# Two graph-attention layers: fp32 queries, a new order at the end of a layer, and one more tile per 16 groups fetched row by row on ScalarE's queue

## The diff under test

1. Queries stay fp32: the table of queries has one fp32 part, stored straight from the projected tile, and the steps that split them (in the prologue's chunks and in every item of layer 0) are gone. TensorE spreads a tile's queries with one fp32 matmul instead of three bf16 ones; the turned one-hot matrix is kept in fp32.
2. At the end of a layer the last group's messages are made before the node work that was interleaved with that group, its sums are added first, their division comes ahead of the second normalization of the item before, and the pass that split the last queries is gone.
3. Of every 16 groups the last tile of group 13 is fetched on ScalarE's DMA queue, row by row: in 13 of 16 groups ScalarE loads 9 or 10 row numbers into registers and issues as many DMAs of 512 bytes, between the widened one-hot matrix and the next copy of the turned one. GpSimd leaves that tile out. GpSimd's loop has 12 passes of four groups in its body instead of 6, ScalarE's has four instead of one.

```diff
-GATHER_PASSES = 6
+GATHER_PASSES = 12
...
 QUADS = ITERS // 4
+ACT_EVERY = 4 * RING
+ACT_USED_AT = 13
+ACT_PARTS = 13
+ACT_ROWS = [P * k // ACT_PARTS for k in range(ACT_PARTS + 1)]
 assert ITERS == 4 * QUADS + 1 and SP_TILES == 2 * QUADS and TILE_EVERY == 2 * RING
...
         kv_table = [nc.dram_tensor(f"kv_table{l}", (NP_, 2 * D), F32).ap() for l in range(L)]
-        q_table = [nc.dram_tensor(f"q_table{l}", (Q_ROWS, 3 * D), BF16).ap() for l in range(L)]
+        q_table = [nc.dram_tensor(f"q_table{l}", (Q_ROWS, D), F32).ap() for l in range(L)]
...
@@ -368,9 +367,7 @@
                     sp.wait_ge(c_kvq_ready, done(c * (CH // 2) + (w0 + w) // 2 - 1))
                     sp.dma_start(window_rows(kv_table[0], c * CH + w0, w), c_kvq[:, w0:w0 + w, 0:2 * D])\
                         .then_inc(c_kv_stored[half], 16)
-                for half, (w0, w) in enumerate(HALVES):
-                    sp.wait_ge(c_split_ready, done(2 * c + half))
-                    sp.dma_start(window_rows(q_table[0], c * CH + w0, w), c_split[:, w0:w0 + w])\
+                    sp.dma_start(window_rows(q_table[0], c * CH + w0, w), c_kvq[:, w0:w0 + w, 2 * D:3 * D])\
                         .then_inc(c_q_stored[half], 16)
             def zero_sums(l):
...
@@ -506,7 +503,7 @@
                     with pool.Fori(0, (ITERS - 1) // GATHER_PASSES) as trip:
                         for k in range(GATHER_PASSES * RING):
                             gather_group(l * GROUPS + GATHER_PASSES * RING * trip + k, k % RING,
-                                         TILES - int(k % TILE_EVERY == TILE_EVERY - 1))
+                                         TILES - int(k % TILE_EVERY == TILE_EVERY - 1 or k % ACT_EVERY == ACT_USED_AT))
                     for s in range(RING - 1):
                         gather_group((l + 1) * GROUPS - RING + s, s)
...
@@ -621,9 +615,7 @@
                 pe.wait_ge(q_win_loaded[s % 2], 16 * (2 * (l * ITERS + i) + s // 2 + 1))
                 pe.wait_ge(query_used, done(n - 1))
                 for t in range(TILES):
-                    for k in range(3):
-                        last = pe.matmul(q_bank[:, t, :], onehot_t[:, s % 2, t, :], q_win[:, s % 2, k * D:(k + 1) * D],
-                                         start=(k == 0), stop=(k == 2))
+                    last = pe.matmul(q_bank[:, t, :], onehot_t[:, s % 2, t, :], q_win[:, s % 2, :], start=True, stop=True)
                 last.then_inc(query_spread, 1)
             def sum_group(s, n):
...
@@ -671,6 +663,8 @@
                         m = l * ITEMS + i - LAG
                         b = m - 1
                         wb = PAIR if first else w
+                        if not edges and first:
+                            sum_group(RING - 1, (l + 1) * GROUPS - 1)
                         for s in range(RING):
                             n = l * GROUPS + 4 * i + s
                             if edges:
...
@@ -690,8 +684,6 @@
                                 sum_group(s - 1, n - 1)
                             if second and s == 0:
                                 project_hidden(l, b, wb)
-                                if not edges and first:
-                                    sum_group(RING - 1, (l + 1) * GROUPS - 1)
                             if first and s == 1:
                                 project_attn(l, m, m - 2, w)
                             if second and s == 3 and l + 1 < L:
...
@@ -757,21 +749,18 @@
                 act.wait_ge(h2_turned, done(m))
                 nc.scalar.copy(h2_t[:, 0:w * P], nt_bank[0:D, 0:w * P]).then_inc(h2_t_ready, 1)
-            def store_kv(l, j, m, w):
+            def store_kvq(l, j, m, w):
                 act.wait_ge(kvq_projected, done(m))
-                act.wait_ge(q_split_ready, done(m - 1))
                 act.wait_ge(kv_stored, 16 * (m + 1))
+                act.wait_ge(q_stored, 16 * (m + 1))
                 for k in range(w // PAIR):
                     last = nc.scalar.copy(kvq[:, k * PAIR:(k + 1) * PAIR, :].rearrange("p w c -> p (w c)"),
                                           (no_bank, hid_bank)[k][:, 0:PAIR * 3 * D])
                 last.then_inc(kvq_staged, 1)
                 act.wait_ge(kvq_staged, done(m))
                 act.dma_start(window_rows(kv_table[l + 1], j * PAIR, w), kvq[:, 0:w, 0:2 * D]).then_inc(kv_stored, 16)
-
-            def store_q(l, j, m, w):
-                act.wait_ge(q_split_ready, done(m))
-                act.dma_start(window_rows(q_table[l + 1], j * PAIR, w), q_split[:, 0:w]).then_inc(q_stored, 16)
+                act.dma_start(window_rows(q_table[l + 1], j * PAIR, w), kvq[:, 0:w, 2 * D:3 * D]).then_inc(q_stored, 16)
             def store_out(j, m, w):
                 act.wait_ge(h2_ready, done(m))
...
@@ -804,6 +793,35 @@
                 act.dma_start(sums[l][bass.ds(first, WIN), :], carry[:, s % 2, :]).then_inc(sums_written, 16)
+            def fetch_rows(l, t, p, first_quad, last_quad):
+
+                if p == ACT_EVERY - 1:
+                    tile, parts = 1, (0,)
+                    if last_quad:
+                        return
+                    act.wait_ge(msg_ready, done(l * GROUPS + ACT_EVERY * t + ACT_USED_AT))
+                    act.sem_inc(act_passed, 1)
+                elif p + 1 < ACT_PARTS:
+                    tile, parts = 0, ((0, 1) if first_quad and p == 0 else (p + 1,))
+                else:
+                    return
+                for c in parts:
+                    r0, r1 = ACT_ROWS[c:c + 2]
+                    _, rows = nc.values_load_multi_w_load_instructions(
+                        act_all[0:1, bass.ds((t + tile) * P + r0, r1 - r0)],
+                        engines=[mybir.EngineType.Activation], min_val=0, max_val=NP_ - 1,
+                        skip_runtime_bounds_check_because="an edge's source is a node, so below N")
+                    for r, row in enumerate(rows):
+                        act.dma_start(act_kv[r0 + r:r0 + r + 1, :], kv_table[l][bass.ds(row, 1), :])\
+                            .then_inc(act_kv_fetched, 16)
+
+            def wait_kv_table(l):
+                if l == 0:
...
@@ -820,14 +838,14 @@
             def stage_chunk(c):
                 for half, (w0, w) in enumerate(HALVES):
-                    act.wait_ge(c_split_ready, done(2 * (c - 1) + half))
                     act.wait_ge(c_kv_stored[half], 16 * (c + 1))
+                    act.wait_ge(c_q_stored[half], 16 * (c + 1))
                     for k in range(w0 // 2, (w0 + w) // 2):
                         act.wait_ge(c_projected, done(c * (CH // 2) + k))
                         nc.scalar.copy(c_kvq[:, 2 * k:2 * k + 2, :].rearrange("p w c -> p (w c)"),
                                        kvq_banks[k % 4][:, 0:6 * D]).then_inc(c_kvq_ready, 1)
-            for stored in c_kv_stored:
+            for stored in (*c_kv_stored, *c_q_stored):
                 act.sem_inc(stored, 16)
             square(0)
             with act.Fori(0, CHUNKS - 1) as c:
...
@@ -872,25 +892,29 @@
                                 if not (start and s == 0):
                                     write_sums(l, 4 * i + s - 1, s - 1, n - 1, start and s == 1)
                                 widen_onehot(s, n)
+                                if fetch:
+                                    fetch_rows(l, t, RING * j + s, first_quad, last_quad)
                             if second and s == 0:
                                 relu_hidden(l, b, wb)
-                                if not edges and first:
-                                    write_sums(l, GROUPS - 1, RING - 1, (l + 1) * GROUPS - 1)
                             if second and s == 3:
                                 if l + 1 < L:
-                                    store_kv(l, i - LAG - 1, b, wb)
+                                    store_kvq(l, i - LAG - 1, b, wb)
                                 else:
                                     store_out(i - LAG - 1, b, wb)
-                    one_pass(0, first=False, second=False, third=False, start=True)
-                    one_pass(1, first=False, second=False, third=False)
-                    one_pass(2, second=False, third=False)
-                    one_pass(3, third=False)
-                    with act.Fori(LAG + 2, ITERS) as i:
-                        one_pass(i)
-                    one_pass(ITERS, edges=False, w=QUAD)
-                    one_pass(ITERS + 1, edges=False, first=False, w=QUAD)
-                    one_pass(ITERS + 2, edges=False, first=False, second=False, w=QUAD)
+                    wait_kv_table(l)
+                    one_pass(0, 0, first=False, second=False, first_quad=True)
+                    one_pass(0, 1, first=False, second=False, first_quad=True)
+                    one_pass(0, 2, second=False, first_quad=True)
+                    one_pass(0, 3, first_quad=True)
+                    with act.Fori(1, QUADS - 1) as t:
+                        for j in range(4):
+                            one_pass(t, j)
```

(130 more changed lines are left out.)

64 lines of the change are left out of this document (15 added, 49 removed).

## The program it belongs to

```python
h = relu(layernorm(x))
for l in range(2):
    Q, K, V, Ee = h @ WQ[l], h @ WK[l], h @ WV[l], edge_attr @ WE[l]      # 4 heads of 16
    s = sum(K[src] * Q[dst] * Ee, axis=-1) / sqrt(16)                     # per edge and head
    score = exp(clip(s, -5, 5))
    wV = segment_sum(V[src] * score, dst);  Z = segment_sum(score, dst)
    h1 = layer_norm(h + (wV / (Z + 1e-6)) @ WO[l] + bO[l])
    h = layer_norm(h1 + relu(h1 @ W1[l] + b1[l]) @ W2[l] + b2[l])
return x + h
```

## The kernel as it stood

| | |
|---|---|
| time, median of 3 (lowest, highest) | 4072.91 us (4071.44, 4078.04) |
| the profiled execution's own time, its span | 4071.61 us, 4069.7 us |
| busy: GpSimd, TensorE, VectorE, ScalarE | 2931.1, 2629.1, 2508.9, 1008.6 us |
| granted TensorE clock, mean | 0.68 of full speed |
| gathers issued by GpSimd | 3078 |
| first gather begins; last gather begins | 95.7 us; 4017.1 us |
| chain that ended last | 69% GpSimd gathers, 23% issue |

### Profiler output for the unedited kernel

One profiled execution on the slowest core, in us unless ns is written; L12 is line 12 of the kernel. 1 busy time (PEld: TensorE's weight loads), 2 busy tenths in 40 slices (PEclk: granted clock), 3 DMA queues, 4 the chain that ended last, 5 costly groups with the idle time before them and its releaser, 6 DMA issues.

```text
span 4069.7 us, 102114 instructions
## 1 busy us (share of the span) xinstructions
PE 2629.1 (65%) x24555; PEld 2453.9 (60%) x24555; DVE 2508.9 (62%) x8926; ACT 1008.6 (25%) x2034; POOL 2931.1 (72%) x3091
## 2 busy tenths in 40 slices
PE   5467667676666667766736666666666666666665
PEld 3466666666566666656636665666656666666564
DVE  7366666666666666666635666666666566666665
ACT  4122222222222222222212222222222222222221
POOL 0777777777777777777737777777777777777773
PEclk8666676667766676677656676766676666666766
DMA  5333333333333333333323333333333333333331
GB/s 173 117 93 95 93 92 96 93 93 92 96 93 92 96 91 93 92 96 93 89 67 106 92 88 91 88 88 90 90 89 89 90 89 88 89 90 89 91 89 49
DMA packets 333264, 377.21 MB, mean 93 GB/s; under 512 B 193890, under 2 KB 231907, under 8 KB 332739
## 3 DMA queue, kind: packets, MB, share of 16 engines
q0 software_dynamic: 98496, 201.92, 18.6%
q1 hardware_dynamic: 163204, 148.86, 12.8%
q10 hardware_dynamic: 71168, 23.01, 2.3%
HBM read 332.19 MB, written 41.28 MB: 92 GB/s over the span
## 4 chain that ended last, share of the span: by engine, by line
POOL 69%; issue 23%; DVE 2%; SPq 2%; PE 1%; DMA 1%; POOLq 1%; ACT 0%; DVEq 0%; ACTq 0%
POOL kv L501 69%; SPq L404 1%; DMA sums<-zeros 0%; POOLq L499 0%; SPq L398 0%; POOLq L497 0%; PE acc_bank L636 0%; DMA kv<-kv_table,src_slot 0%; DMA q_table<-c_split 0%; PE hid_bank L576 0%; DMA q_table<-zeros 0%; PE e_bank L655 0%; DVE rstd L961 0%; DVE msg L1205 0%; DVE ssq L960 0%
## 5 line engine op out<-in xcount | busy, mean ns | idle before, releaser
L501 POOL DMA_INDIRECT kv<-kv_table,src_slot x3078 | 2927.2, 951 | 1086.4 <-issue 994.2
L615 PE MATMUL e_bank<-we_sb,attr 128*128 128x128 f32 x3136 | 755.8, 417 | 1305.6 <-DVE prod L1174 655.5
L615 PEld LDWEIGHTS e_bank<-we_sb,attr 128*128 128x128 f32 x3136 | 650.3, 307 | 1365.0 <-DMA attr<-in_edge_attr_t 759.3
L1174 DVE TENSOR_TENSOR prod<-kv,e_bank 128x512 f32<-128x512 f32 (+1 forms) x392 | 266.2, 679 | 1081.0 <-DMA kv<-kv_table,src_slot 1032.2
L636 PE MATMUL acc_bank<-msg,onehot_f 128*80 128x68 f32 x6272 | 840.2, 321 | 35.0 <-ACT onehot_f L793 35.0
L636 PEld LDWEIGHTS acc_bank<-msg,onehot_f 128*80 128x80 f32 x6272 | 813.2, 236 | 35.6 <-ACT onehot_f L793 35.6
L625 PEld LDWEIGHTS q_bank<-q_win,onehot_t 80*128 80x128 bf16 x9408 | 411.2, 113 | 55.1 <-issue 54.8
L787 ACT ACTIVATE msg<-clip 128x32 f32<-128x32 f32 x392 | 89.8, 229 | 1392.4 <-DVE clip L1193 1355.4
L782 ACT COPY onehot_t<-t_bank 80x1024 bf16<-80x1024 bf16 x393 | 394.0, 1003 | 157.1 <-PE t_bank L608 114.0
L625 PE MATMUL q_bank<-q_win,onehot_t 80*128 80x64 bf16 x9408 | 432.9, 212 | 0.0
L793 ACT CAST onehot_f<-onehot 128x640 f32<-128x640 bf16 x392 | 284.0, 725 | 470.4 <-issue 397.4
(11 more groups left out here) (133 smaller groups left out, 2362.6 us busy)
## 6 DMA issues: line engine op xcount, KB each, us to landing
attr<-in_edge_attr_t SPq DMA_DIRECT2D x392, 256.0 KB
sp_kv<-kv_table SPq DMA_DIRECT2D x6144, 0.5 KB
kv<-kv_table,src_slot POOLq DMA_INDIRECT x3078
q_win<-q_table SPq DMA_DIRECT2D x392, 30.0 KB
sums<-carry ACTq DMA_DIRECT2D x392, 21.2 KB
sums<-zeros SPq DMA_DIRECT2D x8, 850.0 KB, 6.8
nsum<-sums SPq DMA_DIRECT2D x94, 68.0 KB
kv_table<-kvq ACTq DMA_DIRECT2D x47, 128.0 KB
```

What stands on the lines that cost most here:

```text
L501: nc.gpsimd.indirect_dma_start(out=kv[:, s, t, :], out_offset=None, in_=kv_table[l][:, :], in_offset=bass.IndirectOffsetOnAxis(ap=src_slot ...
L615: last = pe.matmul(e_bank[:, t::TILES // 2, :], attr[:, s, t * P:(t + 1) * P], we_sb[:, l, :], start=True, stop=True)
```

## Timing with the edit

Run time went up by 1.7%.

| | before | after |
|---|---|---|
| median (lowest to highest), us | 4072.47 (4071.44 to 4078.04) | 4146.82 (4134.26 to 4150.44) |
| ratio, 95% interval | | 1.0174 (1.0151 to 1.0198) |
| span of the profiled execution, us | 4069.7 | 4146.6 |
| first gather begins, us | 95.7 | 81.7 |
| first gather to the pause between the layers, us | 1933.9 | 1977.3 |

The kernel is 1.7% slower; the forecast was 4030 us, faster. The rows of the table add up to the difference of the spans: -14.0 + 43.4 + 4.0 + 41.5 + 2.0 = 76.9 us. The prologue gave what it should. The loss lies in the edge loops, which were to become 15 us shorter each and became over 40 us longer.

What follows compares the result with a forecast made beforehand. GpSimd was taken to bound the kernel with 3078 gathers of 1.25 us each: 4073 - 30 (gathers) - 18 (prologue) - 8 (layer ends) + 10 (layer starts) = 4027 us, stated as 4030, between 4005 and 4072; faster 0.85.

Steps and rivals of the forecast that it cites:

- The prologue: Before the first gather: dropping the splits saves 2.3 us for each of six chunks and 4 us behind the flag, about 18 us.
- ScalarE's slack: Edge loop: ScalarE is free 5.88 us from its one-hot copy to the next exponential, so about 5 us of rows just fit.
- Occupation: Edge loop: with the rows and their register loads added, ScalarE would be some 85% occupied.
- The forecast's slow case: Edge loop: a row costs ScalarE 0.7 us or more, GpSimd waits for messages, about 4087 us; slower given 0.10.
- The price of the block: ScalarE's queue: ten rows at 0.43 us each, SyncE's issue cost, and their register loads take about 5 us.
- The gathers: GpSimd in the edge loop: 12 gathers fewer a layer, 24 x 1.25 = 30 us saved.
- The new order at a layer's end: The two layer ends, 56.47 us without gathers: about 4 us saved, twice, 8 us.
- The fp32 matmuls: Query matmuls on TensorE: its group gets about 1 us longer, hidden by the waiting for gathers.
- The start of a layer: Where groups queue behind the zeroing of the sums, ScalarE's rows get in the way: 5 us lost per layer, 10 in all.
- the DMAs themselves: Rival from the experiments: 3072 more DMAs hold up the loads on SyncE's queue; no size of loss or chance in the prediction.

## Review

### Why the prediction was wrong

The main cause of the slowdown, shown: ScalarE's in-order queue is held for 5.34 us in 13 of 16 groups, by the register loads and the row DMAs, and what other engines wait for stands behind them. With one DMA in place of the rows the changed kernel took 4018.35 us, 128 us less than the 4146.82 us of the change. With the fetches alone on the kernel before, it took 4175.49 us, 103 us more than before. The same rows without register loads took 4031.31 us, 0.9881 of the kernel before.

- **ScalarE's slack: wrong, and it decided the sign.** The prediction set about 5 us of rows and loads against the 5.88 us that ScalarE was free in one group, found that they just fit, and let it be 85% occupied. The slack lay at another place than the rows: it stood behind the copy of the turned one-hot matrix, ahead of the exponential, and the rows went ahead of that copy, where ScalarE had been idle for 0.40 us in the mean. So every microsecond of them put off the copy, TensorE's query matmuls behind it and VectorE's logits behind those. The group was not a fair sample either: over the layer ends and all 392 groups the wait of ScalarE's exponential for VectorE summed to 1355.4 us, 3.46 us a group. And slack is not a store to be emptied. By how long ScalarE is held behind the widened matrix, the runs line up so (copies are ScalarE's copies of zeros into scratch; in the runs with copies and with nothing, one plain DMA per tile stands for its 128 row DMAs):

| held behind the widened matrix in 13 of 16 groups | by | ratio to before |
|---|---|---|
| 0 us | nothing | 0.9866 |
| 2.52 us | three copies | 0.9873 |
| 2.49 us | row DMAs, no register loads | 0.9881 |
| 4.20 us | five copies | 0.9931 |
| 5.04 us | six copies | 1.0053 |
| 5.34 us | register loads and row DMAs (the change) | 1.0174 |

  The lengths are means over the groups of each trace. The first 2.5 us were free, the next 1.7 us cost 0.6% of the time, and the 0.84 us after that 1.2%. The bend comes before the rows' 5.34 us, at a ScalarE that is far from fully occupied.

- **Occupation was the wrong measure.** The forecast's slow case needed 0.7 us a row, since only then would ScalarE be out of time. The kernel was slower at 0.40 us a row. (That case also set 161 us for 16 groups of the kernel before; from the first to the last gather of a layer, 1933.9 us for 196 groups, it is 157.9 us. And 24 stretches of 163 in place of 161 us would lose 48 us, not 40.) With the same rows moved ahead of the copy of the sums and of ScalarE's copies for the nodes' own work it took 4684.32 us, 537 us more, with the same work for every engine; TensorE's waits for those node copies went from 108 to 669 us. What counts is the loop of waits that the rows lie in: ScalarE's copy of the turned matrix, TensorE's query matmuls and sums, VectorE's logits, ScalarE's exponential. That the rows lengthen such a loop is shown by this run and by the waits on both sides of the rows; which edges close it in each group was read from the traces and not tested one by one.

- **The price of the block: undersized.** About 5 us were forecast, of which 4.3 us were rows, so 0.7 us was left for the loads. Rows took 0.40 us each, less than forecast. The load of 9 or 10 numbers took ScalarE 2.18 us in the median (0.79 to 2.50 us), with SyncE's 16 numbers at 1.14 us in the same trace. Its length goes with where the part begins: 10 numbers took 1.0 us where the first stands at a multiple of four in the list and 2.2 us elsewhere, and the change cut each 128 numbers into 13 parts of which 9 begin elsewhere. No run moved the cuts, but all 312 loads follow this. The load also keeps the rows from starting under the widening copy: without loads they ended 2.49 us behind it, with loads 5.34 us. Without the loads the kernel took 4031.31 us, by its ratio 4024 us beside this before: near the forecast of 4030 us, whose other terms held (below). The Trainium skill, "Runtime: NRT & Kernel Launch", section "Instruction fetch mechanics", puts a register load at about 200 ns per register even in bulk, in a passage on loads from HBM; these loads read SBUF. The long kind, 2.18 us for ten, agrees. The short kind, 1.0 us for ten, and SyncE's 1.14 us for 16, 71 ns each, do not, and there the measurement decides.

- **The gathers: right.** 24 gathers of 1.25 us, 30 us, were forecast. Without row fetches on ScalarE the changed kernel took 4050.14 us with all 3078 gathers and 4018.35 us with 3054 and one plain DMA in place of each tile left out: 31.8 us.

- **The prologue: right in kind, a little less in size.** 18 us were forecast from dropping the splits; the first gather began 14.0 us earlier (81.7 against 95.7 us).

- **The new order at a layer's end: right.** 8 us were forecast for both ends. Without the fetches the pause between the layers fell from 56.5 to 51.4 us and the stretch after the last gather from 52.6 to 49.3 us, 8.3 us together. With the fetches both are longer than before, 60.4 and 54.6 us, as the other engines lag behind the gathers there.

- **The fp32 matmuls: right, hidden.** With fp32 queries, the new order and no fetches the kernel took 4050.14 us, 22 us less than before, with TensorE busy 3072 instead of 2629 us.

- **The start of a layer: right.** 5 us lost per layer were forecast. GpSimd stalled 4.64 and 5.81 us there, against 0.72 and 0.45 us before. It was only a small part of what the rows cost.

- **Not the DMAs themselves.** With all 3072 of them and no register loads the ratio to before was 0.9881, with copies of the same length in their place 0.9873: some 3 us. The Trainium skill, "Trainium Kernel Development and Optimization", section "Key Constraints", says that issuing from several engines' queues only saves the sequencer's issue time, since the transfers share the same 16 DMA engines. The gain of this case agrees, as it was issue time alone: 31.8 us for 24 gathers on GpSimd. It was paid for in ScalarE's queue.

What stays open: six copies held ScalarE 5.04 us and gave 1.0053, the rows 5.34 us and 1.0174. A straight line from five copies through six reaches 1.010 at 5.34 us. The rest, some 0.8% or 30 us, may be the curve, which bends upward, the unevenness of the loads (4.5 us held in some groups, 5.7 us in others), a share of the DMAs in company with the loads, or TensorE's clock: the granted clock was 0.666 to 0.670 in the runs of the change and 0.688 to 0.697 with six copies, and a query matmul took 339 against 321 ns, 0.3 us more in the 16 of a group. No run separates these. Nor is it shown what the change would gain with parts that begin at multiples of four; by the 4.5 us of its short blocks, which lie between five and six copies, my estimate is a time between 0.993 and 1.005 of before.

### What to carry to other kernels

A wait that an engine shows in the trace of a tuned kernel is not free time: before work is put into it, ask what stands behind it in that engine's program and who waits for that, and take the mean wait over all groups, not one group. A filler of known length at the intended place (here copies into scratch) measures in one run how much fits; here 2.5 us of a 9.8 us group did and 5 us did not. Price a row fetched by a computed address with its register load, measured for that very cut of the list, and look at how far the load keeps the DMAs from being issued under a running instruction.

### What the runs showed of the hardware that was not expected

- A load of 10 registers from SBUF took 0.99 to 1.07 us on ScalarE's queue where its first number stood at a multiple of four in the list (4 bytes each), and 2.17 to 2.50 us elsewhere; 9 registers took 0.79 to 0.87 and 1.96 to 2.01 us. On SyncE's queue 16 registers from a multiple of 16 took 1.14 us in the median. These fit an estimate of some 0.28 us for four numbers that begin at a multiple of four and some 0.21 us for each other number.
- Row DMAs with fixed addresses were issued by ScalarE's queue while its copy was still running: they began 0.02 us after a copy of 0.73 us did, and ten of them took 3.51 us.
- TensorE's busy time could rise by 17% (2629 to 3072 us) in a kernel that became 0.5% faster.
